# The setup stage of an encoder-decoder attention kernel merged into its first compute stage

### What does this kernel compute?

```python
# x: (8, 100, 128) fp32, ctx_1024: (8, 1444, 128) fp32; D = 128, 16 heads of 8, MD = 128
def _ln(x, s, b):
    m = jnp.mean(x, axis=-1, keepdims=True)
    v = jnp.mean((x - m) ** 2, axis=-1, keepdims=True)
    return (x - m) * jax.lax.rsqrt(v + EPS) * s + b

def _rel_bias(emb, qlen, klen):
    rp = jnp.arange(klen)[None, :] - jnp.arange(qlen)[:, None]
    bucket = jnp.where(rp < 0, jnp.minimum(-rp, MD - 1), jnp.minimum(rp, MD - 1) + MD)
    return emb[bucket].transpose(2, 0, 1)
...
# _mha: q, k, v = split of (xkv @ w_in.T + b_in) into 16 heads,
# softmax(q @ k.T / sqrt(8) + bias) @ v, then @ w_out.T + b_out
# encoder over ctx_1024: the part that the change touches prepares it
eb = _rel_bias(enc_rel, Ts, Ts)
x = src
x = x + _mha(_ln(x, enc_n1_s, enc_n1_b), _ln(x, enc_n1_s, enc_n1_b), enc_in_w, enc_in_b, enc_out_w, enc_out_b, eb)
h = _ln(x, enc_n2_s, enc_n2_b)
x = x + (jax.nn.relu(h @ enc_ff1_w.T + enc_ff1_b) @ enc_ff2_w.T + enc_ff2_b)
memory = x
# then: decoder self-attention over 100 tokens, cross-attention to memory, feed-forward,
# and a last attention of the 10 best tokens of each batch to memory
```

### What does the change do?

`setup_phase` is gone; its buffers, loads, VectorE work and stores are now inside `norm_and_project_phase`. SyncE issues the constants that the first norm needs ahead of all others, then the three encoder projection weights, then the bias inputs, then the other weights; TensorE, ScalarE and VectorE wait for the first group by a semaphore. VectorE computes the edges after the first norm, lowers the band behind the projection of batch 0, cuts it behind those of batches 1 and 2, and computes four steps behind each of batches 3 to 6. SyncE stores each slice behind the stores of a batch. The loops of SyncE and VectorE over the batches are unrolled. The later stages are unchanged.

```diff
--- before
+++ after
-def setup_phase(nc, m):
...
+BAND_AT = {1: (0,), 2: (1, 2)}
+STEPS_AT = {3: (0, 1, 2, 3), 4: (4, 5, 6, 7), 5: (8, 9, 10, 11), 6: (12, 13, 14, 15)}
...
-            with hinted_loop(nc, sp, 0, B) as b:
+            def load(pairs, signal):
+
+                for dst, src in pairs:
+                    sp.dma_start(dst, src).then_inc(signal, 16)
+
+            load([(m.mean_w[:, :], m.inputs["mean"]), (m.eps[:, :], m.inputs["eps"]), (m.vec[:, :], m.inputs["vec"])]
+                 + [(m.rowv[:, j, :], m.inputs["rowv"][j:j + 1, :].to_broadcast([128, D])) for j in range(len(ROWV))], s_first)
+            split_at = 128 * 3
+            load([(m.w[:, 0:split_at], m.inputs["w"][:, 0:split_at])], s_weights)
+            load([(left[:, :], m.inputs["edge"][0:1, :].to_broadcast([128, H])), (right[:, :], m.inputs["edge"][1:2, :].to_broadcast([128, H]))], s_edge)
+            for i in range(4):
+
+                src = bass.AP(m.inputs["rev"].tensor, SUB - 1, [[RLEN - 1, SUB], [SUB * RLEN, H], [1, BW]])
+                sp.dma_start(band[SUB * i:SUB * i + SUB, :, :], src).then_inc(s_band_in, 16)
+            load([(tile_ind[:, :], m.inputs["tile_ind"])], s_ind)
+            load([(m.w[:, split_at:], m.inputs["w"][:, split_at:]), (m.ident[:, :], m.inputs["ident"]), (m.den_sel[:, :], m.inputs["den_sel"]),
+                  (m.head_mask[:, :], m.inputs["head_mask"]), (m.score_b[:, :], m.inputs["score_b"])], s_rest)
+
+            def store_band(s):
+
+                sp.wait_ge(s_band, s + 1)
+                for i in range(4):
+                    dst = m.d_band[:, SUB * s:SUB * s + SUB, i, :].rearrange("h r w -> r h w")
+                    sp.dma_start(dst, piece[s][SUB * i:SUB * i + SUB, :, :]).then_inc(s_out, 16)
+
+            def store_step(h):
+
+                sp.wait_ge(s_step, h + 1)
+                for s in range(3):
+                    sp.dma_start(m.d_step[h, NT * s:NT * s + NT, :], steps[32 * s:32 * s + NT, h % 4, :]).then_inc(s_step_out[h % 4], 16)
+
+            for b in range(B):
                 for c in range(NC):
...
+                for s in BAND_AT.get(b, ()):
+                    store_band(s)
+                for h in STEPS_AT.get(b, ()):
+                    store_step(h)
+            sp.wait_ge(s_out, 16 * 12)
+            for i in range(4):
+                sp.wait_ge(s_step_out[i], 48 * H // 4)
+            sp.wait_ge(s_rest, 16 * 5)
...
+            pe.wait_ge(s_first, 16 * (3 + len(ROWV)))
             norm(0)
+            pe.wait_ge(s_weights, 16)
             with hinted_loop(nc, pe, 0, B - 1) as b:
...
+            act.wait_ge(s_first, 16 * (3 + len(ROWV)))
             deviate(0)
...
+            ordered = [0]
+
+            def then(ins):
+
+                ordered[0] += 1
+                ins.then_inc(s_v, 1)
+                dve.wait_ge(s_v, ordered[0])
+
+            def edges():
+
+                dve.wait_ge(s_edge, 32)
+                then(nc.vector.tensor_copy(m.left[:, :], left[:, :]))
+                then(nc.vector.tensor_copy(m.right[:, :], right[:, :]))
+                then(nc.vector.tensor_tensor(delta[:, :], right[:, :], left[:, :], ALU.subtract))
+                then(nc.vector.tensor_copy(dpiece[0][:, :], delta[:, :]))
+                then(nc.vector.tensor_tensor(drest[:, :], delta[:, :], dpiece[0][:, :], ALU.subtract))
+                then(nc.vector.tensor_copy(dpiece[1][:, :], drest[:, :]))
+                then(nc.vector.tensor_tensor(dpiece[2][:, :], drest[:, :], dpiece[1][:, :], ALU.subtract))
+                for s in range(3):
+                    then(nc.vector.tensor_copy(dsel[32 * s:32 * s + 32, :], dpiece[s][32 * s:32 * s + 32, :]))
+
+            def lower_band():
+
+                dve.wait_ge(s_band_in, 64)
+                then(nc.vector.tensor_tensor(band[:, :, :], band[:, :, :], left[:, :].unsqueeze(2).to_broadcast([128, H, BW]), ALU.subtract))
+                for i in range(4):
+
+                    w = SPLIT - SUB * i + HALO
+                    part = band[SUB * i:SUB * i + SUB, :, 0:w]
+                    then(nc.vector.tensor_tensor(part, part, delta[SUB * i:SUB * i + SUB, :].unsqueeze(2).to_broadcast([SUB, H, w]), ALU.subtract))
+
+            def cut_band():
+
+                then(nc.vector.tensor_copy(piece[0][:, :, :], band[:, :, :]))
+                nc.vector.tensor_tensor(rest[:, :, :], band[:, :, :], piece[0][:, :, :], ALU.subtract).then_inc(s_band, 1)
+
+            def cut_rest():
+
+                dve.wait_ge(s_band, 1)
+                nc.vector.tensor_copy(piece[1][:, :, :], rest[:, :, :]).then_inc(s_band, 1)
+                dve.wait_ge(s_band, 2)
+                nc.vector.tensor_tensor(piece[2][:, :, :], rest[:, :, :], piece[1][:, :, :], ALU.subtract).then_inc(s_band, 1)
+
+            def step(h):
+
+                dve.wait_ge(s_ind, 16)
+                if h >= 4:
+                    dve.wait_ge(s_step_out[h % 4], 48 * (h // 4))
+                nc.vector.tensor_scalar(steps[:, h % 4, :], tile_ind[:, :], dsel[0:96, h:h + 1], None, ALU.mult).then_inc(s_step, 1)
+
+            dve.wait_ge(s_first, 16 * (3 + len(ROWV)))
             norm(0)
-            with hinted_loop(nc, dve, 0, B - 1) as b:
+            edges()
+            for b in range(B - 1):
                 norm(b + 1)
                 project(b)
+                if b == 0:
+                    lower_band()
+                if b == 1:
+                    cut_band()
+                if b == 2:
+                    cut_rest()
+                for h in STEPS_AT.get(b, ()):
+                    step(h)
             project(B - 1)
...
-PHASES = [setup_phase, norm_and_project_phase, attention_phase, context_phase,
+PHASES = [norm_and_project_phase, attention_phase, context_phase,
           target_attention_phases, target_forward_phase, last_attention_phase]
```

More of the change, by code:

```diff
@@ L189, in norm_and_project_phase @@
         v = sb("v", [KT, H, NT, HD], fp32)
+        band = sb("band", [128, H, BW], fp32)
+        rest = sb("rest", [128, H, BW], fp32)
+        piece = [sb(f"band_piece{s}", [128, H, BW], bf16) for s in range(3)]
+        left = sb("left", [128, H], fp32)
+        right = sb("right", [128, H], fp32)
+        delta = sb("delta", [128, H], fp32)
+        drest = sb("drest", [128, H], fp32)
+        dpiece = [sb(f"delta_piece{s}", [128, H], bf16) for s in range(3)]
+        dsel = sb("dsel", [128, H], fp32)
+        tile_ind = sb("tile_ind", [96, T], bf16)
+        steps = sb("steps", [96, 4, T], bf16)
         mean_ps, var_ps, q_ps, k_ps, v_ps = (ctx.enter_context(nc.psum_tensor(f"{n}_ps", [128, 512], fp32)) for n in ("mean", "var", "q", "k", "v"))
@@ L195, in norm_and_project_phase @@
         x_in, q_st, k_st = ([nc.alloc_semaphore(f"p1_{n}{c}") for c in range(NC)] for n in ("x_in", "q_st", "k_st"))
+        s_first, s_weights, s_rest, s_edge, s_band_in, s_ind, s_v, s_band, s_step, s_out = (nc.alloc_semaphore(f"s_{n}") for n in (
+            "first", "weights", "rest", "edge", "band_in", "ind", "vector", "band", "step", "out"))
+        s_step_out = [nc.alloc_semaphore(f"s_step_out{i}") for i in range(4)]
         block = ctx.enter_context(nc.Block())
```

### What did one profiled run look like?

One profiled execution on the slowest core, in us unless ns is written; L12 is line 12 of the kernel. 1 busy time (PEld: TensorE's weight loads), 2 busy tenths in 40 slices (PEclk: granted clock), 3 DMA queues, 4 the chain that ended last, 5 costly groups with the idle time before them and its releaser, 6 DMA issues. The chain is left out here.

```text
span 4900.6 us, 187259 instructions
## 1 busy us (share of the span) xinstructions
PE 4363.8 (89%) x70786; PEld 2402.5 (49%) x70786; DVE 3631.8 (74%) x7506; ACT 3046.7 (62%) x5487; POOL 1328.1 (27%) x2290
## 2 busy tenths in 40 slices
PE   2657999999999999999999999999968785799968
PEld 0223555555555555555555555555523344544436
DVE  5557898988988988888888898889833334566522
ACT  0334787787877888788777787778743441134422
POOL 0553323323323233232332332323211213200000
PEclk9667999999999999999999999999989996689978
DMA  4332111111111111111111111111113323101012
GB/s 102 116 111 59 44 49 38 48 44 40 48 43 44 49 41 46 46 41 49 41 46 46 41 45 45 41 48 38 32 57 104 94 83 81 39 20 33 20 41 64
DMA packets 203827, 259.42 MB, mean 53 GB/s; under 512 B 120987, under 2 KB 161867, under 8 KB 202946
## 3 DMA queue, kind: packets, MB, share of 16 engines
q0 software_dynamic: 91136, 145.97, 11.4%
q1 hardware_dynamic: 111938, 102.51, 7.6%
HBM read 183.82 MB, written 61.86 MB: 50 GB/s over the span
## 5 line engine op out<-in xcount | busy, mean ns | idle before, releaser
L624 DVE CUSTOM_DVE_ANT_0 a_ps<-a_ps,strip 121x722 f32<-121x722 f32 (+1 forms) x3072 | 2745.4, 932 | 347.2 <-PE a_ps L675 234.0
L764 ACT ACTIVATE probs<-b_ps 121x482 f32<-121x482 f32 (+3 forms) x4608 | 2474.1, 572 | 684.4 <-PE b_ps L693 386.9
L690 PE MATMUL b_ps<-queries,keys 111*32 111x482 bf16 (+3 forms) x18432 | 1799.8, 368 | 43.7 <-PE o_ps L704 39.9
L675 PE MATMUL a_ps<-keys,queries 108*32 108x361 bf16 (+1 forms) x24576 | 1539.8, 322 | 54.3 <-DMA v_in<-d_v 28.4
L704 PE MATMUL o_ps<-probs,values 121*32 121x361 f32 x12288 | 1224.5, 466 | 0.4 <-ACT probs L764 0.4
L675 PEld LDWEIGHTS a_ps<-keys,queries 108*32 108x32 bf16 (+1 forms) x24576 | 574.4, 96 | 637.3 <-DVE tops L624 372.4
L690 PEld LDWEIGHTS b_ps<-queries,keys 111*32 111x32 bf16 (+1 forms) x18432 | 551.9, 96 | 508.5 <-ACT probs L764 275.2
L693 PE MATMUL b_ps<-band,ident 96*32 96x284 bf16 (+42 forms) x8704 | 654.3, 246 | 2.7 <-issue 2.7
L507 POOL DMA_DIRECT2D queries<-d_qp x384 | 223.8, 583 | 1243.0 <-PEq L734 1202.2
L704 PEld LDWEIGHTS o_ps<-probs,values 121*32 121x32 f32 x12288 | 380.0, 111 | 166.2 <-ACT probs L764 1.0
L624 DVE DVE_READ_ACCUMULATOR2_ANT tops<- 121x1 f32 (+1 forms) x3072 | 432.6, 141 | 1.5 <-issue 1.5
(11 more groups left out here) (250 smaller groups left out, 3415.2 us busy)
## 6 DMA issues: line engine op xcount, KB each, us to landing
band<-d_band POOLq DMA_DIRECT2D x128, 213.0 KB, 3.0
queries<-d_qp POOLq DMA_DIRECT2D x384, 67.7 KB, 2.6
keys<-d_kp POOLq DMA_DIRECT2D x384, 67.7 KB, 2.7
strip<-in_line POOLq DMA_DIRECT2D x48, 328.0 KB, 3.9
keys<-d_step POOLq DMA_DIRECT2D x128, 101.5 KB, 3.2
d_att<-result SPq DMA_DIRECT2D x512, 11.3 KB
d_vc<-c_vc SPq DMA_DIRECT2D x24, 257.1 KB
x_vals<-d_vc SPq DMA_DIRECT2D x8, 771.4 KB
```

The lines of the kernel that those rows point to most:

```text
L624: nc.vector.tensor_tensor_reduce(out=block_ps, in0=block_ps, in1=strip[i][0:rows, x0:x0 + HALF].rearrange("p (c x) -> p c x", c=2), scale= ...
L675: last = nc.tensor.matmul(a_ps[p:p + w, 2 * half + c, 0:KC], queries[j][0:A_ROWS, KT * t + p:KT * t + p + w], keys[j][0:A_ROWS, HALF * hal ...
L690: last = nc.tensor.matmul(b_ps[p:p + w, c, 0:QL[c]], keys[j][0:ROWS, KT * t + p:KT * t + p + w], queries[j][0:ROWS, QS[c]:QS[c] + QL[c]], ...
L764: nc.scalar.activation(probs[0:rows, t % 2, QS[c]:QS[c] + QL[c]], b_ps[0:rows, c, 0:QL[c]], ACT.Exp).then_inc(exp_out, 1)
```

### What were the times without the change?

| | |
|---|---|
| time, median of 3 | 4910.68 us (4896.52 to 4911.14) |
| time of the profiled execution | 4903.3 us |
| span of the profiled execution | 4900.6 us |
| busy share of the span | PE 89%, PEld 49%, DVE 74%, ACT 62%, POOL 27% |
| mean granted TensorE clock | 0.937 |

### What did the forecast say?

Setup was taken as pure delay before a norm stage bound by a ring through VectorE, TensorE, GpSimd and ScalarE, no single engine. 75 us removed less 19 given back makes 56 us faster: 4856 us, between 4838 and 4876.

### Faster or slower?

The kernel now needs 1.1% less time.

| | before | after |
|---|---|---|
| time, median | 4910.35 us (6 runs) | 4854.99 us (4851.47 to 4864.14, 6 runs) |
| ratio after to before | | 0.9892, 95% interval 0.988 to 0.9904 |
| span of the profiled execution | 4900.6 us | 4850.3 us |
| first matmul of the norm | 83.41 us | 8.01 us |
| first matmul of attention | 379.83 us | 338.98 us |

The kernel is 55 us (1.1%) faster, 1 us from the forecast 4856 us. The stage marks do not add up as forecast, though: the norm starts 75.4 us earlier, attention only 40.9 us earlier, and the rest of the gain comes behind attention's start.

A forecast was written before the change was run, and what follows sets the result against it.

The forecast's parts named there:

- The start: First norm: starts at about 8 us instead of 83.4 once x and six small constant loads land, removing 75 us.
- What VectorE's inserted work gives back: Norm stage, between batches: lowering 10.6 us, cuts 3 each, steps nothing, edges 2 remain after idle time absorbs part; about 19 us.
- The sum: Whole kernel: 75 us removed less 19 us given back, 56 us faster, stated as 4856 us.
- The way to the other side: Attention's start: TensorE's clock still low for some 120 us, adding 60 us or more, about 4918 us; chance of slower 0.02.

### Why the prediction hit the time and missed two of its terms

**The main cause.** The setup stage, which stood alone in front of the norm, no longer delays it: the first norm matmul moved from 83.4 to 8.0 us. Some 34.5 us of these 75 come back inside the stage, so that attention starts 40.9 us earlier, and the merged program is about another 14 us faster behind attention's start. By the medians that is 4910.35 to 4854.99 us. The first part is shown by the marks in the traces and by the runs below, the cause of the last part is open.

**The start (right).** The prediction took the norm to start at about 8 us once the small constants lead the queue; it started at 8.01 us. Both parts of the change are needed: with the stages merged but the loads in their old order the first matmul came at 28.3 us and the kernel took 4881.2 us, so the order is worth 20 us of the start (26 us of the whole time) and the merge 55.

**What VectorE's inserted work gives back (wrong: 19 us forecast, 34.5 measured).** The prediction priced each slice by its time in the old stage, where VectorE worked alone, and let VectorE's wait of 4.4 us per batch for ScalarE's normalised output absorb part of it. By slices the sum had 10.6 us for lowering the band, 3 for each of the two cuts, nothing for the steps and 2 for the edges; the intervals between batches grew by 14.6, 6.9 and 6.9, 3.1 and 3.1 us. Both halves failed for the same reason. Behind a projection GpSimd is cutting q and k, and there GpSimd and VectorE block each other: a GpSimd subtraction of 1.1 us took 5.73 us beside VectorE's 5.37 us lowering, a step of 0.59 us took 1.32 us, and the inserted work as a whole 56 us instead of 39. ScalarE's normalised output hangs on GpSimd's cuts, so it came late as well, and behind both cuts and one group of steps VectorE still waited for it, 8.1 us in three waits, where it had waited 26.4 us in six before.

Two kernels show it. Without the inserted work, stores kept, attention started at 307.5 us instead of 339.0. With reductions of the same length that read one buffer and write one column, for 39.3 us in all, it started at 319.1 us and GpSimd's subtractions stayed at 1.1 us. So plain occupancy cost 11.6 us, less than the 16.6 us forecast for it, blocking cost 19.9 us, and the last 3 us are the edges and ScalarE's table load of 1.28 us, which the wait for x had hidden before. The steps, forecast as free, added 0.8 to 1.2 us per batch in three of their four batches and 0.3 us in the last. TensorE's clock does not explain the loss: in the kernel before a batch took 32.7 us at a granted clock of 0.87 and at 0.66.

The Trainium skill, page "SBUF — State Buffer", section "Who interferes with whom", says that a VectorE instruction with two SBUF inputs, or in a two-port mode, contends with a GpSimd instruction that reads SBUF, and that whoever is second waits for the whole instruction of the other. This case's trace agrees: GpSimd's subtraction started at 61.95 us, 0.6 us into VectorE's lowering, ended at 67.68 us, 0.96 us after VectorE's end at 66.72. The inserted subtractions of VectorE read two on-chip buffers, and so do GpSimd's subtractions, which could be read from the code and the rows of the kernel before. The steps and casts read one tensor and were longer too: a step as above, the casts 2.7 and 2.9 us instead of 2.5.

**Behind attention's start (not forecast: 0 us, measured about 10 to 15; the cause is open).** From attention's first matmul to the end the kernel before took 4520.8 and 4519.0 us in two traces, the changed kernel 4511.3 us, and the changed kernel with its norm held back by about 47 us 4505.6 us. That last one began attention at 385.6 us, 5.8 us later than the kernel before, and yet took 4900.4 us against 4910.1. So the gain does not come from an earlier start. Nor is it common to every merged program: with the old order of the loads this part took 4520.5 us and without the inserted work 4521.0, as in the kernel before, and with the reductions 4514.7. And unrolling two loops in the kernel before made it 4535.3 us, 14.5 us more, with the same code behind the mark. What does divide the programs is the attention stage alone: 3248 to 3255 us in the three traces with a setup stage, 3240 to 3247 us in the five merged ones (3248 before the change, 3243 after). GpSimd's issues of keys stood idle for 45 us in the first three and for 39 us in the five. That is a difference that goes with the gain, and not a cause that is shown. By median less first matmul this part is 4530 and 4527 us in two sets of runs of the kernel before, 4534 us with its loops unrolled, and 4515 to 4527 us in the five merged ones.

**The sum (right by two errors).** 75 - 19 = 56 us was forecast and 55.4 us measured, but as 75.4 - 34.5 + 14.5, the last by the medians. The time was hit by luck: the sum gave back 15 us too little, and the some 14 us behind it were not in it. (From 4910.7 us the sum itself gives 4854.7 us, not the stated 4856.)

**The way to the other side.** It was that an earlier attention would find TensorE's clock at about half for some 120 us and lose 60 us or more. It did not happen: the granted clock was 0.50 from 320 to 360 us and 0.68 from 360 to 400 us, then 1.00, as it had been 0.50, 0.68 and 1.00 in the stretches 40 us later in the kernel before. What followed attention's start was the same stretch at the low level.

### What carries over to other kernels?

Work moved into the idle time of an engine must be priced with what its neighbours do there, not by its time in a quiet stage: for VectorE, look up whether GpSimd works at that place. Subtractions that read two on-chip buffers suffered here, and so did the bf16 steps and the casts, which read one; the one-input reductions did not. Slices placed where GpSimd waits might avoid the loss; no run tried that. When stages are merged, the constants that the first computation waits for should lead the queue; here the order alone was worth 20 us of its start.

### What did the runs show that was not expected?

- VectorE and GpSimd blocking each other cost 19.9 us of the stage for 39 us of inserted work, more than the work's own 11.6 us.
- A program change that leaves the later stages' code alone moved their time, both ways: by the traces the part behind attention's start was 9.5 us shorter in the changed kernel, and 14.5 us (0.3%) longer when two loops ahead of it were unrolled in the kernel before. A difference of 0.3% is thus no proof for a cause in the stage that was changed; marks at the stages' starts tell the two apart.
- Three broadcast loads of 64 KB took 1.40 us to issue at the head of the queue (from 2.69 us) and 7.45 us behind the large loads.
